# Another place for the gather's last panel, and another order of the last weight splits

**Profile.** One profiled execution on the slowest core, in us unless ns is written; L12 is line 12 of the kernel. 1 busy time (PEld: TensorE's weight loads), 2 busy tenths in 40 slices (PEclk: granted clock), 3 DMA queues, 4 the chain that ended last, 5 costly groups with the idle time before them and its releaser, 6 DMA issues.

```text
span 851.0 us, 11076 instructions
## 1 busy us (share of the span) xinstructions
PE 827.3 (97%) x4271; PEld 705.7 (83%) x4271; DVE 502.6 (59%) x778; ACT 196.2 (23%) x245; POOL 456.9 (54%) x343
## 2 busy tenths in 40 slices
PE   8999999999999999999999999999999996999996
PEld 6888888888898899788888888778889896988885
DVE  6465659200018566897553687766656554579986
ACT  5111131111111113443213012222222332212110
POOL 4028777787777788885888788787600000000000
PEclk9999999999999999999999999999999997999999
DMA  9977965453786433868886578268767589797771
GB/s 328 379 305 277 349 194 156 136 164 87 200 258 166 116 88 98 292 238 285 281 287 222 208 270 269 48 192 228 221 206 265 152 245 336 237 364 273 250 240 71
DMA packets 113401, 191.02 MB, mean 224 GB/s; under 512 B 15826, under 2 KB 86490, under 8 KB 108480
## 3 DMA queue, kind: packets, MB, share of 16 engines
q1 hardware_dynamic: 63696, 131.51, 46.0%
q10 hardware_dynamic: 37264, 43.80, 15.1%
q0 software_dynamic: 12384, 14.95, 7.6%
HBM read 114.42 MB, written 75.58 MB: 223 GB/s over the span
## 4 chain that ended last, share of the span: by engine, by line
PE 85%; DMA 5%; DVE 5%; ACT 2%; issue 1%; ACTq 1%; SPq 0%; DVEq 0%
PE ps L1854 19%; PE ps L1711 17%; PE ps L1766 12%; PE ps L1889 10%; PE ps L1871 9%; PE ps L1797 8%; PE ps L1944 4%; PE ps L1740 2%; DMA spare<-in_x 1%; DMA u<-adj_out 1%; PE ps L1695 1%; DMA xin<-s0t_scr 1%; DVE u L1078 1%; ACT outb L865 1%; PE ps L1652 1%
## 5 line engine op out<-in xcount | busy, mean ns | idle before, releaser
L747 POOL DMA_INDIRECT adj_out<-loops,idx_out x160 | 244.0, 1525 | 65.0 <-issue 65.0
L747 POOL DMA_INDIRECT adj_in<-mult,idx_in x160 | 197.2, 1232 | 86.4 <-issue 86.4
L1854 PE MATMUL ps<-u 128*128 128x512 f32 x840 | 190.7, 389 | 1.4 <-DVE u L1078 1.4
L1854 PEld LDWEIGHTS ps<-u 128*128 128x128 f32 x840 | 157.6, 188 | 34.3 <-issue 1.6
L1766 PE MATMUL ps<-wx 128*128 128x512 f32 (+1 forms) x576 | 109.4, 351 | 1.5 <-ACT outb L865 1.5
L1766 PEld LDWEIGHTS ps<-wx 128*128 128x128 f32 x576 | 93.9, 189 | 17.1 <-ACT outb L865 2.1
L1871 PE MATMUL ps<-u,panel_tiles 128*128 128x512 f32 (+1 forms) x400 | 93.9, 393 | 1.8 <-DVE u L1078 1.8
L1797 PE MATMUL ps<-wx,u 128*128 128x256 f32 (+5 forms) x640 | 94.8, 309 | 0.3 <-DVE ht L1357 0.3
L1797 PEld LDWEIGHTS ps<-wx,u 128*128 128x128 f32 (+1 forms) x640 | 86.6, 191 | 7.3 <-DVE ht L1357 0.7
L1711 PE MATMUL ps<-wx 128*128 128x512 f32 x384 | 89.6, 392 | 0.0
L1871 PEld LDWEIGHTS ps<-u,panel_tiles 128*128 128x128 f32 (+1 forms) x400 | 74.5, 188 | 18.0 <-issue 2.2
(11 more groups left out here) (218 smaller groups left out, 930.9 us busy)
## 6 DMA issues: line engine op xcount, KB each, us to landing
left_scr<-u SPq DMA_DIRECT2D x7, 2560.0 KB, 9.4
u<-left_scr SPq DMA_DIRECT2D x7, 2560.0 KB, 9.8
xt_scr<-wx ACTq DMA_DIRECT2D x10, 1024.0 KB, 10.6
wx<-xt_scr SPq DMA_DIRECT2D x16, 512.0 KB, 4.0
u<-halves_scr SPq DMA_DIRECT2D x14, 512.0 KB, 4.7
adj_in<-u POOLq DMA_DIRECT2D x4, 1600.0 KB, 25.2
adj_out<-u POOLq DMA_DIRECT2D x4, 1600.0 KB, 14.5
wx<-adj_in SPq DMA_DIRECT2D x5, 1280.0 KB, 7.0
```

The source lines that it names most:

```text
L747: pool.indirect_dma_start(table, bass.IndirectOffsetOnAxis(ap=index[0:EP, j:j + 1], axis=0), counts[0:EP, j:j + 1], None, bounds_check=CEL ...
L1854: ins = nc.tensor.matmul(ps[:, product_bank(g, i, p), :], left_op[n % 2][:, p, k, left, :], right_op[n % 2][:, k, right, :], start=(not on ...
```

**Starting point.**

| what | value |
|---|---|
| time, median of 3 runs | 853.41 us (853.07 to 855.98) |
| the profiled execution's own time | 852.77 us |
| its span | 851.0 us |
| TensorE matmuls busy | 827.3 us (97%) |
| TensorE weight loads busy | 705.7 us (83%) |
| VectorE busy | 502.6 us (59%) |
| ScalarE busy | 196.2 us (23%) |
| granted TensorE clock, mean | 0.992 |

**Task.**

```python
x = _layernorm(x + gnn(x, src, dst, ...))             # the stages before
h = jnp.einsum('nd,od->no', x, W) + b                 # weight of the convolution
norm = deg_inv_sqrt[row] * deg_inv_sqrt[col]          # edges plus self loops
out = jax.ops.segment_sum(norm[:, None] * h[col], row, num_segments=num_nodes)
x = _layernorm(x + out)
```

**Change tried.** The fourth chunk's panel is loaded into `panel_tiles` where the first chunk's panel lay, and its load waits for the first chunk's products and panel sum instead of the second's. The loads of the weight rows 3 to 7 change their places in the queue: row 2 after the second chunk's panels, rows 3 to 6 after the fourth chunk's panel, row 7 ahead of the two left tiles of the weight stage (it was behind them and the bias). The splits stand behind other blocks m: rows 0 to 3 as before, row 4 behind block 19 instead of 20, row 5 behind 22 instead of 24, rows 6 and 7 behind 25 and 28 instead of after the last block. The splits of rows 6 and 7 on ScalarE wait for the second chunk instead of the whole gather. The loads of the residual rows behind the gather wait for all of the panel sums.

```diff
         m2_panels = [panels_at(panel_tiles, PER, 1), panels_at(u_flat, XT_AT - 2 * PSIZE, 2), panels_at(u_flat, XT_AT, 1),
-                     panels_at(u_flat, XT_AT - PSIZE, 1)]
+                     panels_at(panel_tiles, PER, 1)]
...
             for c in range(1, 4):
                 if c == 3:
-                    sp.wait_ge(g_full, KD * 2)
-                    sp.wait_ge(s_step, NT * 2)
+                    sp.wait_ge(g_full, KD)
+                    sp.wait_ge(s_step, NT)
                 load_panels(adj_out, c, m2_panels[c], m2_full)
-                for k in {1: (2, 3), 2: (4, 5), 3: (6,)}[c]:
+                for k in {1: (2,), 2: (), 3: (3, 4, 5, 6)}[c]:
                     sp.wait_ge(w_lo_done, KD * GCN + k - 1)
                     load_w(GCN, k)
...
+            sp.wait_ge(w_lo_done, KD * GCN + 6)
+            load_w(GCN, 7)
             sp.wait_ge(g_full, KD * 3)
             sp.wait_ge(s_step, NT * 3)
...
             sp.dma_start(bias[:, :], b_gcn.rearrange("(a d) -> a d", a=1).broadcast_to([P, D])).then_inc(bias_full, 16)
-            sp.wait_ge(w_lo_done, KD * GCN + 6)
-            load_w(GCN, 7)
             sp.wait_ge(g_full, KD * 4)
-            sp.wait_ge(s_step, NT)
+            sp.wait_ge(s_step, NT * 4)
...
-                elif l == GCN and k == 5:
+                elif l == GCN:
                     act.wait_ge(g_full, 2 * KD)
                     act.wait_ge(s_step, 2 * NT)
-                elif l == GCN:
-                    act.wait_ge(g_full, 32)
-                    act.wait_ge(s_step, 4 * NT)
...
-                if m in (4, 9, 13, 16, 20, 24):
-                    split_hi(GCN, (4, 9, 13, 16, 20, 24).index(m))
+                if m in (4, 9, 13, 16, 19, 22, 25, 28):
+                    split_hi(GCN, (4, 9, 13, 16, 19, 22, 25, 28).index(m))
             store_g(31)
-            split_hi(GCN, 6)
-            split_hi(GCN, 7)
...
-                if m in (4, 9, 13, 16, 20, 24):
-                    split_lo(GCN, (4, 9, 13, 16, 20, 24).index(m))
-            split_lo(GCN, 6)
-            split_lo(GCN, 7)
+                if m in (4, 9, 13, 16, 19, 22, 25, 28):
+                    split_lo(GCN, (4, 9, 13, 16, 19, 22, 25, 28).index(m))
```

**Predicted.** TensorE was taken to bound the kernel, pausing in the gather only for the last chunk's panel. Removing 5.6 us of waiting and 3.3 us of slow clock, less 1.2 us for the split, gave 7.7 us: 846.0 us, range 843.8 to 849.6.

**After the run.** Change in run time: -0.47%.

The changed kernel took 849.99 us (median of seven runs, 847.61 to 851.48), the kernel before 853.62 us beside it: a ratio of 0.9953, 95% interval 0.9937 to 0.9970. That is 3.6 us, about half of what was forecast.

What follows compares the result with a forecast made beforehand.

Steps and rivals of the forecast that it cites:

- the wait of 5.6 us: Before the last chunk's 160 matmuls: TensorE's 5.59 us stand for the panel would go, all on the path.
- the split of row 4: Third chunk, VectorE: the fifth weight row's split, now ahead of the panel sum's last two steps, was counted at 1.2 us.
- about 3.3 us of slow clock: Last chunk: its matmuls would take about 17.4 us instead of 20.69 at clock 1.00.
- no other stop replaces the first: Before the last chunk: the condition set on saving about 3.3 us of slow clock.
- a wait of some 2.2 us: Before the last chunk: TensorE's existing 1.01 us wait for the third chunk's sum, plus 1.2 us for the earlier split.
- a count of 106 matmuls: Gather: 106 matmuls in 11.5 us at clock 1.00, the basis for about 17.4 us for the last chunk's 160.
- the left tiles are issued some 4 us later: Before the weight stage: issue some 4 us after 714.67, landing at 729, in time for a start at about 732.
- the panel could be issued only once the third chunk's place was read: Kernel before, last chunk's panel: this was given as why TensorE stood 5.59 us.
- the forecast's 17.4 us: Last chunk: time for its 160 matmuls at clock 1.00, instead of 20.69 us.

Runs made afterwards that it cites:

- The six other kernels: Follow-up kernels, each the changed kernel with its panel sum, waits, splits, load queue or left tiles varied; medians 850.02, 849.27, 848.40, 851.45, 849.89 and 848.57 us.
- the early sum: Changed kernel with VectorE's first four steps of the third chunk's panel sum put ahead of that chunk's first eviction; 850.02 us, ratio 0.9961.

**Why the prediction was half right.**

The forecast was 846.0 us, 7.7 us less; the medians gave 3.6 us, and the two profiles 4.1 us from the gather's first matmul to the end (216.68 to 212.62 us). The main cause of the gain is the panel wait: TensorE stood 1.01 + 5.59 us ahead of the last chunk before and 2.00 us after. The shortfall lies in TensorE's clock: at the end of the 2.00 us that were left it fell from 1.00 to 0.50 for some 6.8 us, so that the last chunk took 20.88 us as against 20.69 us. That the stop did this is shown: a kernel that differs from the changed one only by nine matmuls which nobody reads, filled into this wait, ran the last chunk in 18.11 us. But its time was 849.27 us (0.9946 of the kernel before, where the change has 0.9953; the same within their intervals): in its profile a stop further on took back most of what the clock gave.

- That the panel's early load takes the wait of 5.6 us off the path: right. The last chunk starts 80.56 us after the gather's first matmul instead of 84.88 us.
- That the split of row 4, put one block earlier, delays the third chunk's panel sum by about 1.2 us: right in kind, 0.99 us in size (a wait of 2.00 us for 1.01 us). With the panel and the loads of rows 3 to 6 moved and the splits left where they were the wait was 1.28 us, so by these two profiles the earlier splits made 0.72 us of it.
- That about 3.3 us of slow clock are saved: this step failed. It was put under the condition that no other stop replaces the first, and in the next paragraph a wait of some 2.2 us was counted in the very same place, but the 3.3 us stayed in the sum. By the kernel with the wait filled the refund at stake was 2.6 us (20.69 - 18.11; the 3.3 us came from a count of 106 matmuls that took in some of the panel sum's, which starts in that window at 739.73), and the stop of 2.00 us alone withheld it. The sum without it is 5.6 - 1.2 = 4.4 us, close to what the profiles show.
- That the left tiles are issued some 4 us later and still land in time: right, 4.8 us later counted from the gather's start, and no wait.
- What was not seen is that the next limits stand close behind. With four steps of the sum put earlier TensorE didn't stand before the last chunk, which took 18.11 us, and the time was 850.02 us: a store of the last chunk took 11.6 us to land beside the left tiles, the last panel sum came 3.07 us late and the clock fell again. With the left tiles held back until that sum the late sum was gone (no stop), and TensorE stood 2.71 us for the tiles instead. With the wait filled the next stop was 1.69 us at the products of halves. The six other kernels that were run reach the weight stage 99.0 to 100.0 us after the gather's start, the change itself 101.64 us; at the end they stand at 210.7 to 212.9 us, the change at 212.62 us. Only the one with the splits left where they were kept most of its lead in the profile (210.71 us); in time the lead is not shown (0.9951 of the kernel before).

One reading of the forecast was wrong without harm to its sum: that the panel could be issued only once the third chunk's place was read. In the kernel before, the panel waited for the second chunk's place, whose products ended at 691.9 us and whose panel sum TensorE turned at 691.76 us; yet it was issued at 708.06, as the timeline of the kernel before shows (L484 loads a weight row, L490 a panel):

```profile
707.63 0.32 SPq L484 DMA_DIRECT2D late<-wt_scr  x1
...
708.06 0.67 SPq L490 DMA_DIRECT2D u<-adj_out  x1
```

Ahead of it in SyncE's queue stood the load of weight row 5, which waited for the split of row 3, done by VectorE at 707.6 us. The change moved that load behind the panel and also gave the panel another place. No run parts the two. By these rows the other place alone would have left the panel behind row 5's load, and the other order alone would have let it go from about 692 us; both are estimates.

The Trainium skill, page "DMA: Bandwidth & Descriptors", section "Issuing engines are not separate DMA queues", says that transfers started by different engines end up on the same 16 DMA engines and interleave. The runs agree: ScalarE's store took 11.6 us beside SyncE's loads of 2.5 MB and at most 4.8 us (720.51 to 725.29) with these loads held back.

Whether the slow clock of the kernel after costs the same in every execution stays open: seven executions had mean clocks of 0.992 to 0.996, and only one, with 0.992, was profiled. That the next limits differ so little from each other (210.7 to 212.9 us from the gather's start to the end) was measured, not explained.

**What to carry to other kernels.**

When a wait goes away, look for the wait just behind it on the same engine before booking anything that depends on the engine not standing at all: a slow clock need not be paid back while a stop remains, and a stop of 2.00 us cost this kernel's last chunk as much clock as one of 5.59 us. Before moving a buffer to get a load out sooner, look at what stands ahead of that load in its queue: before the change it was another load, behind a wait of its own. Filling a short wait of TensorE with matmuls that nobody reads is a cheap way to tell the wait's price from the clock's. And a load moved out of a stretch, or a stretch that runs faster, meets other transfers: in three of the six other kernels a store that had to free a buffer set the next limit.

**What the runs showed of the hardware.**

- Stops of TensorE and what came behind: after 0.71 us the clock stayed at 1.00; after 1.28 us it went on at 1.00 for some 2.1 us of matmuls, then read 0.50 for about 3.4 us; after 2.00 us it was 0.50 at once, for some 6.8 us. So the fall may come when the engine is already busy again.
- The length of a stop did not settle it. With the wait filled, a stop of 1.69 us ahead of the products of halves left the clock at 1.00 (60 matmuls in 13.89 us, where other kernels take 13.76 to 14.03 us); with the early sum a stop of 3.07 us read 1.00 to its end, and the 4.0 us behind it 0.57.
- At 1.00 the last chunk's 160 matmuls take 18.11 us; the forecast's 17.4 us, from a count of matmuls in a window of the profile, was 4% short.
- One store of 256 KB by ScalarE, 4.8 us at most when SyncE's loads of the left tiles and the bias were held, took 11.6 us beside them.
